# First norm by batch, k and q by chunk, output by halves, in the last pair of a gated graph network with attention

**Profiler page.** The page is one execution under the profiler, slowest core; times in us unless marked ns, Lnnn a source line. Parts: engine busy times, 40 slices in busy tenths (PEclk is TensorE's granted clock), DMA queues, the critical chain, the costliest instruction groups (busy, mean ns, idle before and its releaser), DMA issues.

```text
span 1342.8 us, 27611 instructions
## 1 busy us (share of the span) xinstructions
PE 1287.5 (96%) x8256; PEld 1079.0 (80%) x8256; DVE 1043.8 (78%) x2699; ACT 905.5 (67%) x2219; POOL 412.0 (31%) x391
## 2 busy tenths in 40 slices
PE   6989999999999999999999999999999999999976
PEld 5768878888888888888888888888888888888754
DVE  5457868878787887878778887887878778777877
ACT  4447667676667767667775767767666776777665
POOL 2232432233233322432243233322432243224301
PEclk9999999999999999999999999999999999999968
DMA  5023343453323444243453224444242454323474
GB/s 163 19 47 75 26 87 61 64 95 50 61 49 67 89 63 78 34 83 57 63 95 60 55 46 78 76 63 89 31 76 56 63 94 63 59 44 49 63 120 42
DMA packets 98979, 88.96 MB, mean 66 GB/s; under 512 B 12652, under 2 KB 98924, under 8 KB 98936
## 3 DMA queue, kind: packets, MB, share of 16 engines
q1 hardware_dynamic: 98936, 88.43, 38.5%
HBM read 20.72 MB, written 8.39 MB: 22 GB/s over the span
## 4 chain that ended last, share of the span: by engine, by line
PE 61%; SPq 12%; issue 7%; DMA 5%; POOL 3%; DVE 3%; ACT 3%; POOLq 0%; DVEq 0%; ACTq 0%
PE gate_bank L564 39%; SPq L486 6%; PE score_bank L564 6%; SPq L533 6%; DMA q_stack<-qT_lo 4%; PE score_bank L689 4%; PE mix_bank L736 3%; PE gate_bank L634 2%; PE mix_bank L564 2%; PE flip_bank L721 1%; PE score_bank L721 1%; DVE x L1022 1%; PE score_bank L651 1%; POOL kept L1156 1%; POOL rstd L1161 1%
## 5 line engine op out<-in xcount | busy, mean ns | idle before, releaser
L1145 POOL TENSOR_TENSOR rhT_lo<-rhT,rhT_hi 128x512 fp32r<-128x512 f32 x96 | 123.2, 1298 | 639.9 <-ACT rhT_hi L768 639.8
L853 ACT ACTIVATE stage<-stage,stat 128x256 f32<-128x256 f32 x496 | 246.6, 500 | 52.4 <-DVE stat L1063 52.0
L1063 DVE CUSTOM_DVE_ANT_0 stage<-score_bank,mask 128x256 f32<-128x256 f32 x496 | 189.0, 420 | 68.7 <-PE score_bank L689 60.0
L564 PE MATMUL gate_bank<-aT_hi,w_hi 128*128 128x512 f32 x576 | 230.4, 400 | 2.0 <-DVE w_lo L920 1.7
L564 PE MATMUL gate_bank<-aT_hi,w_lo 128*128 128x512 f32 x576 | 227.7, 395 | 0.0
L564 PE MATMUL gate_bank<-aT_lo,w_hi 128*128 128x512 f32 x576 | 178.2, 395 | 0.0
L867 ACT ACTIVATE probsT<-stage 128x512 f32<-128x512 f32 x248 | 150.3, 624 | 18.8 <-DVE stage L1076 18.7
L564 PEld LDWEIGHTS gate_bank<-aT_hi,w_hi 128*128 128x128 f32 x576 | 108.3, 188 | 23.5 <-issue 2.1
L564 PEld LDWEIGHTS gate_bank<-aT_lo,w_hi 128*128 128x128 f32 x576 | 107.0, 188 | 24.5
L564 PEld LDWEIGHTS gate_bank<-aT_hi,w_lo 128*128 128x128 f32 x576 | 108.5, 188 | 20.5
L689 PEld LDWEIGHTS score_bank<-k_stack,q_stack 96*128 96x128 f32 x496 | 82.3, 192 | 39.0 <-DMA q_stack<-qT_lo 17.1
(11 more groups left out here) (204 smaller groups left out, 3343.0 us busy)
## 6 DMA issues: line engine op xcount, KB each, us to landing
k_stack<-kT_hi SPq DMA_DIRECT2D x124, 128.0 KB, 3.7
q_stack<-qT_hi SPq DMA_DIRECT2D x124, 128.0 KB, 3.3
xT_in<-xT SPq DMA_DIRECT2D x32, 256.0 KB, 3.8
x_in<-x SPq DMA_DIRECT2D x32, 256.0 KB, 4.1
out<-y SPq DMA_DIRECT2D x32, 256.0 KB, 3.5
k_stack<-kT_lo SPq DMA_DIRECT2D x62, 128.0 KB, 4.0
...
```

The source lines that it names most:

```text
L564: last = nc.tensor.matmul(psum, left_at(left[l], c), right_at(right[r], c), start=(start and n == 0), stop=(stop and n == wanted[-1]), ski ...
L853: nc.scalar.activation(L.neg_scores[:, h % 2, n, :], L.neg_scores[:, h % 2, n, :], ACT.Exp, scale=-1.0, bias=L.stat[b][:, n, 0, h:h + 1], ...
L1063: nc.vector.tensor_tensor_reduce(out=L.neg_scores[:, h % 2, n, :], in0=L.score_bank[h % 2][:, n * N:(n + 1) * N], in1=mask[:, n, :], scale ...
L1145: nc.gpsimd.tensor_tensor(rhT_lo[:, c, :], rhT[:, c, :], rhT_hi[:, c, :].bitcast(f32), ALU.subtract).then_inc(rh_lo_made, 1)
```

**Timings so far.**

- time, median of three runs: 1342.0 us (1341.97 to 1344.4)
- the profiled execution's own time: 1344.55 us
- its span: 1342.8 us
- PE busy over the span: 1287.5 us, 96%
- DVE, ACT, POOL busy: 1043.8 (78%), 905.5 (67%), 412.0 us (31%)

**Computes.**

```python
x = _layernorm(x + gnn(x, adj, adj, w3, u3, w4, w5, u5))          # 32 batches of 256x256
x = _layernorm(x + attention(x, adj, Wq, bq, Wk, bk, Wv, bv, Wo, bo))

# gnn, three steps:
a_in = jnp.einsum('nm,bmd->bnd', in_mat, h)
a_out = jnp.einsum('nm,bmd->bnd', out_mat, h)
av = jnp.concatenate([a_in, a_out], axis=-1)
z = jax.nn.sigmoid(_lin(av, w3_w, w3_b) + _lin(h, u3_w, u3_b))
r = jax.nn.sigmoid(_lin(av, w4_w, w4_b) + _lin(h, u3_w, u3_b))
hv = jnp.tanh(_lin(av, w5_w, w5_b) + _lin(r * h, u5_w, u5_b))
h = (1.0 - z) * h + z * hv

# attention, 8 heads of 32:
scores = jnp.einsum('bqhd,bkhd->bhqk', q, k) / jnp.sqrt(jnp.float32(HD))
scores = scores + (1.0 - adj)[None, None, :, :] * -1000000000.0
attn = jax.nn.softmax(scores, axis=-1)
out = jnp.einsum('bhqk,bkhd->bqhd', attn, v).reshape(b, n, d)
return out @ Wo + bo
```

**Patch.** Only the last pair differs. The sum y1, its statistics and the norm are done once for each batch (y1b, normb, npowb) in place of once for the pair. For the side lane, k and q are no longer two products one after the other in one bank: for each chunk c, k and q of that chunk are two halves of gate bank c (kq), each chunk has its own copy-out (kq_hi, kq_lo), and the stack transfers wait for their chunk alone. The output sum, statistics, norm and store are done by halves of 128 rows (y2h, npowh, norm2h, storeh). All five lists of the last pass are new; the side lane's eight score passes move ahead of most of the main lane's. The lists are shown in part.

```diff
 TENSOR_FINAL = in_order("""
...
-    score:13+1 wl:20 v:21 score:14+1 w:21 wl:21 score:15+1 tri:00+1 score:16+1 t:20 t:21 mix:03+1
-    mix:07+1 score:17+1 vv:10+1 tr:10+1 x1:00 x1:10 k:00 k:10 st:10+1 st:11+1 q:00 q:10 st:12+1 st:13+1
-    o:00+1 st:14+1 st:15+1 ol:00+1 st:16+1 st:17+1 tri:10+1 score:00 score:01 mix:13+1 score:02 score:10
-    score:11 score:03 score:12 score:13 score:04 score:05 mix:17+1 score:06 score:07 score:14 score:15
-    score:16 tr:00 score:17 vv:00 tr:10 o:10+1 ol:10+1 tri:00 st:00 st:01 st:02 st:03 st:10 tri:10 st:11
-    st:04 st:05 st:12 st:13 st:06 st:14 mix:03 st:15 st:07 st:16 vv:10 st:17 mix:07 mix:13 mix:17 o:00
-    ol:00 o:10 ol:10
+    score:13+1 w:21 wl:21 score:14+1 score:15+1 t:20 tri:00+1 score:16+1 t:21 score:17+1 mix:03+1
+    mix:07+1 vv:10+1 tr:10+1 x1:00 kq:00 x1:10 kq:01 st:10+1 k:10 st:11+1 st:12+1 st:13+1 q:10 st:14+1
+    st:15+1 o:00+1 st:16+1 ol:00+1 st:17+1 score:00 score:01 score:02 score:03 tri:10+1 score:04
+    score:05 score:06 mix:13+1 score:07 score:10 score:11 score:12 score:13 mix:17+1 tr:00 score:14
+    score:15 score:16 score:17 vv:00 tr:10 o:10+1 ol:10+1 tri:00 st:00 st:01 vv:10 st:02 st:03 st:10
+    st:04 st:11 st:05 tri:10 st:12 st:06 st:13 st:07 mix:03 st:14 st:15 mix:07 st:16 st:17 mix:13 o:00
+    ol:00 mix:17 o:10 ol:10
 """)
 POOL_FINAL = in_order("""
...
-    kg:20 rh_lo:20 rh_lo:21 kg:21 keep:20 keep:21 npow:20 npow2:00+1 x1_bo:00 x1_bo:10 npow2:10+1
-    npow2:00 npow2:10
+    keep_x:00 keep:20 kg:21 npow2:10+2 keep:21 npowb:20 npowb:21 npow2:00+1 x1_bo:00 npow2:10+1 x1_bo:10
+    npowh:00 npowh:01 npowh:10 npowh:11
 """)
 DMA_FINAL = in_order("""
...
-    mx:00+1 k_sh:10+1 q_sh:10+1 k_st:10+1 k_sh:11+1 q_sh:11+1 q_st:10+1 k_st:11+1 q_st:11+1 store:00+2
-    inv:00+1 mx:10+1 store:10+2 k_sh:00 k_sh:01 q_sh:00 k_sh:10 q_sh:10 k_st:00 q_st:00 q_sh:01 k_st:10
-    q_st:10 k_sh:11 q_sh:11 k_st:01 q_st:01 k_st:11 q_st:11 inv:10+1 store:00+1 mx:00 mx:10 inv:00
-    inv:10 store:10+1 store:00 store:10
+    mx:00+1 k_sh:10+1 q_sh:10+1 k_st:10+1 k_sh:11+1 q_st:10+1 q_sh:11+1 k_st:11+1 q_st:11+1 inv:00+1
+    store:00+2 mx:10+1 q_sh:00 k_sh:00 q_sh:01 k_sh:01 q_st:00 k_st:00 k_sh:10 q_st:01 q_sh:10 k_st:01
+    q_sh:11 k_sh:11 k_st:10 q_st:10 q_st:11 k_st:11 inv:10+1 store:10+2 mx:00 mx:10 store:00+1 inv:00
+    inv:10 store:10+1 storeh:00 storeh:01 storeh:10 storeh:11
 """)
@@ -496,17 +497,26 @@
                         load_pair(j + 1)
                     L, at = lane_of(j, b)
                     if name == "q_sh":
-                        sp.wait_ge(L.q_hi_made, at(1, 0))
+                        if L is side:
+                            sp.wait_ge(L.k_hi_made, c + 1)
+                        else:
+                            sp.wait_ge(L.q_hi_made, at(1, 0))
                         stand_alone(sp)
                         wait_ge(sp, L.flipped, at(HEADS, (c + 1) * HEADS_PER_CHUNK - HEADS - 1))
                         stack(L.q_stack, L.qT, c, Q_PARTS, "hi", L.q_stacked)
...
                     if name == "k_sh":
-                        sp.wait_ge(L.k_hi_made, at(1, 0))
+                        if L is side:
+                            sp.wait_ge(L.k_hi_made, c + 1)
+                        else:
+                            sp.wait_ge(L.k_hi_made, at(1, 0))
                         stand_alone(sp)
                         wait_ge(sp, L.flipped, at(HEADS, (c + 1) * HEADS_PER_CHUNK - HEADS - 1))
                         if L is side:
@@ -514,7 +524,10 @@
                                          k_stack[STACK:STACK + TOPS, c].bitcast(f32)).then_inc(side.minus_set, 16)
...
+                    if name == "storeh":
+
+                        sp.wait_ge(L.out_made, at(1, c))
+                        sp.dma_start(out[j * PAIR + b, c * P:(c + 1) * P, :], y2[b][:, c, :]).then_inc(stored[b], 16)
...
-                wait_ge(sp, stored[b], PAIRS * 16)
+                wait_ge(sp, stored[b], (PAIRS - 1 + C) * 16)
 
         @block.tensor
...
@@ -643,7 +660,10 @@
                 batch, head = at(1, 0), at(HEADS, h)
                 if name == "x1":
                     pe.wait_ge(lo_ready, len(all_weights))
-                    pe.wait_ge(x1_made, nth(j, 1, 0))
+                    if last_pair(j):
+                        pe.wait_ge(x1_made, nth(j, 1, b))
+                    else:
...
+                if name == "kq":
+
+                    pe.wait_ge(L.x1T_lo_made, batch)
+                    for n, weights in enumerate((w_s["wk"], w_s["wq"])):
+                        last = product(L.score_bank[h][:, n * N:(n + 1) * N], weights, L.x1T, columns(h), whole)
+                    last.then_inc(L.k_prod, 1)
...
-                    if h == 0:
+                    if L is side and h < C:
+                        pe.wait_ge(L.k_lo_made, h + 1)
+                    elif h == 0:
                         pe.wait_ge(L.q_lo_made, batch)
...
+                if name == "kq_hi":
+                    act.wait_ge(L.k_prod, h + 1)
+                    for n, (to, bias) in enumerate(((L.kT[0], raw_bias[:, 6, h:h + 1]), (L.qT[0], bias_q[:, h:h + 1]))):
+                        last = nc.scalar.activation(to[:, h, :], L.score_bank[h][:, n * N:(n + 1) * N],
+                                                    ACT.Identity, bias=bias)
+                    last.then_inc(L.k_hi_made, 1)
...
+                if name == "y1b":
+
+                    b = c
+                    dve.wait_ge(h_turned, nth(i, STEPS, s))
+                    dve.wait_ge(x_kept, nth(i, 1, 0))
+                    for n in range(C):
+                        nc.vector.tensor_tensor(y1[:, n, b, :], gate_bank[2 + n][:, b * D:(b + 1) * D], y1[:, n, b, :],
+                                                ALU.add).then_inc(y1_made, 1)
+                    dve.wait_ge(y1_made, nth(i, C, C * b + C - 1))
+                    for n in range(C):
+                        last = nc.vector.bn_stats(stats1[:, n * PAIR + b, :], y1[:, n, b, :])
+                    last.then_inc(stats1_made, 1)
+                    dve.wait_ge(stats1_made, nth(i, 1, b))
+                    stand_alone(dve)
+                    for n in range(C):
+                        last = nc.vector.bn_aggr(mv1[:, n * PAIR + b, :], stats1[:, n * PAIR + b, :])
+                    last.then_inc(mv1_made, 1)
+                    dve.wait_ge(mv1_made, nth(i, 1, b))
+                    nc.vector.tensor_scalar(var1[:, b * C:(b + 1) * C],
+                                            mv1[:].rearrange("p (n b) k -> p b n k", b=PAIR)[:, b, :, 1], EPS, None,
+                                            ALU.add).then_inc(var1_made, 1)
+                if name == "normb":
+
+                    b = c
+                    wait_ge(dve, main.x1_turned, nth(i, PAIR, -1))
+                    dve.wait_ge(x1_bo_made, nth(i, PAIR, -1))
+                    dve.wait_ge(rstd1_made, nth(i, 1, b))
+                    for n in range(C):
+                        last = nc.vector.tensor_scalar(x1[:, n, b, :], y1[:, n, b, :],
+                                                       mv1[:, n * PAIR + b, 0:1], rstd1[:, b * C + n:b * C + n + 1],
+                                                       ALU.subtract, ALU.mult)
+                    last.then_inc(x1_made, 1)
...
+                if name == "kq_lo":
+                    dve.wait_ge(L.k_hi_made, h + 1)
+                    for n, (to, bias) in enumerate(((L.kT, raw_bias[:, 6, h:h + 1]), (L.qT, bias_q[:, h:h + 1]))):
+                        last = nc.vector.scalar_tensor_tensor(
+                            out=to[1][:, h, :], in0=L.score_bank[h][:, n * N:(n + 1) * N], scalar=bias,
+                            in1=to[0][:, h, :].bitcast(f32), op0=ALU.add, op1=ALU.subtract)
+                    last.then_inc(L.k_lo_made, 1)
...
+                if name == "y2h":
+
+                    n = h
+                    dve.wait_ge(L.o_prod, batch)
+                    dve.wait_ge(x1_bo_made, nth(j, PAIR, b))
+                    wait_ge(dve, stored[b], j * 16)
+                    nc.vector.tensor_tensor(y2[b][:, n, :], L.mix_bank[:, n * D:(n + 1) * D], x1_bo[b][:, n, :],
+                                            ALU.add).then_inc(L.y2_made, 1)
+                    dve.wait_ge(L.y2_made, at(1, n))
+                    nc.vector.bn_stats(stats2[b][:, n, :], y2[b][:, n, :]).then_inc(L.stats2_made, 1)
+                    dve.wait_ge(L.stats2_made, at(1, n))
+                    stand_alone(dve)
+                    nc.vector.bn_aggr(mv2[b][:, n, :], stats2[b][:, n, :]).then_inc(L.mv2_made, 1)
+                    dve.wait_ge(L.mv2_made, at(1, n))
+                    nc.vector.tensor_scalar(var2[b][:, n:n + 1], mv2[b][:, n, 1:2], EPS, None,
+                                            ALU.add).then_inc(L.var2_made, 1)
+                if name == "norm2h":
+                    dve.wait_ge(L.rstd2_made, at(1, h))
```

(113 more changed lines are left out.)

21 lines of the change are left out of this document (1 added, 20 removed).

**After the run.** The edit hardly moved the run time (+0.29%).

The changed kernel takes 1347.57 us (median of 12 runs, 1344.17 to 1349.55); the kernel before took 1343.54 us in 12 runs beside them (1341.97 to 1346.30). The ratio is 1.0029, 95% interval 1.0020 to 1.0037: slower by 2.7 to 5.0 us, where 3.7 us less was forecast. The profiled execution took 1349.01 us, its span is 1347.2 us.

A forecast was written before the change was run, and what follows sets the result against it. The prediction took the matmul engine to be without gaps up to about 1268 us and one chain to set the end after it. Gains of 1.8 + 1.6 + 0.3, 3.7 us, gave 1338.3 us, range 1334.8 to 1341.8.

The forecast's parts named there:

- Its work does not change, so the change can act only on the last 75 us: Matmul engine up to about 1268 us: no gaps and unchanged work, so only the last 75 us could move.
- The norm by batch, 1.5 us gained: Sum and norm ahead of k and q: half of each leaves the path of batch 00, about 1.5 us gained.
- the first stack transfer 1.8 us sooner: Sync queue: first stack transfer issued near 1279.4 in place of 1281.16 us, all 26 transfers moving by 1.8 us.
- chunk 0 and 1 of the side lane near 1291 and 1296 us: Side lane scores: may start near 1291 and 1296 us where they started at 1294.63 and 1302.98.
- Row sums and the final inverse transfers should come 3 to 4 us earlier.: End of the last pair's attention: row sums and final inverse transfers, issued from 1321.08 us, should come 3 to 4 us earlier.
- the term of 1.6 us: Middle term of the forecast sum, beside 1.8 us for the earlier transfers and 0.3 us for the output by halves.
- the main lane's first chunk would be complete with transfer 24 instead of 18: Sync queue, reordered stack transfers: the main lane's first chunk comes later, with transfer 24 instead of 18; no size in us.
- taking side lane heads as soon as they land: Scalar and vector engines, 1290 to 1300 us: would have heads to work on, where they were busy 5.14 and 7.09 us.
- The rival named in the prediction: Main lane waits for late transfers, its eight heads run alone: end unmoved or at 1343.5 us; chance of slower 0.09.
- The output by halves, 0.3 us gained: Output at the end of the last pair: done by halves, saves perhaps 0.3 us, more small instructions taking some back.

**Why the prediction was wrong.**

The measured outcome, 0.29% slower, comes from the new order of the lists. The main cause is the order of the gated part of the last pass: with that part alone back in its old order the changed kernel took 1.0001 of the time before, in place of 1.0029. A second order costs as well: with the side lane finished before the main lane in the lists the changed kernel took 1.0011. With both it took 0.9982, that is 2.4 us below the kernel before. The passes were the split ones in all of these. Put into the old lists alone the split passes took 1.0009 (1.0000 to 1.0019), so they cost 0.2% at most and bring nothing there.

In what follows, the last step's transpose is the first transpose of the third gated step of the last pair, where its attention begins (1267.10 us before, 1269.95 us after), and the tail is the time from it to the end: 75.70 us before, 77.25 us after.

**"Its work does not change, so the change can act only on the last 75 us".** This step failed first. The work before 1268 us is the same, its order in the last pass is not, and the sum had no term for it. From the transpose of step two of the pair before to the last step's transpose, profiles of the six kernels with the old order measure 101.60 to 101.63 us, those of the four with the new one 102.35 to 102.42: 0.8 us, in which the sum y1 comes later. In the profile after, the matmul engine waits 1.08 us for the vector engine's work on a head of the pair before (`stat`) just ahead of that transpose, where it had no such wait before. (Nor had it "no gaps" before: from 40 to 1268 us it was busy for 1205.9 of 1228 us.) In execution times the cost is larger. Three pairs of kernels with the split passes that differ in this order alone give 0.28%, 0.21% and 0.29%, a fourth without the split passes 0.07%. The average of the four is 0.21% or 2.9 us, each uncertain by about 0.14% (the average by 0.07%). So the traces show a good quarter of what the times show. Where the other 1 to 3 us go is open.

A rival for them is the clock. In five of the ten profiles the granted clock of the matmul engine fell near 175 us, where all kernels run the same instructions. Against the kernel before, the matmuls behind that stretch came 1.8 to 2.7 us later in these five, and at most 0.6 us later in the other four. It fell in three profiles of four with the new order and in two of six with the old one, which by itself tells nothing. But each profiled execution is also one of the 10 to 12 timed ones of its kernel. With the old order the two in which the clock fell were the slowest of their kernels (1344.52 against a median of 1342.32 us, 1347.80 against 1345.54). With the new order the one in which it did not fall was the fastest of twelve (1343.70 against 1344.76); of the three in which it fell, two were the third slowest of twelve and the fifth of ten, and one, of the kernel that gave only 0.07%, the slowest of eleven. That would fit a fall that comes more often in some kernels than in others. It is not shown, and no run tells how an order in the last pass could bring it about.

**The norm by batch, 1.5 us gained; the first stack transfer 1.8 us sooner; chunk 0 and 1 of the side lane near 1291 and 1296 us.** The mechanism holds. Behind the last step's transpose x1 came 1.36 us sooner, the first transfer 2.8 us, the side lane's two chunks 3.5 and 6.5 us. The last stack transfer was issued only 1.4 us sooner (29.33 in place of 30.71 us behind the transpose). These need the new queue order: with the splits in the old lists the first transfer was issued only 0.3 us sooner, since a store of the batch before stands ahead of it, and that kernel took 1.0009.

**"Row sums and the final inverse transfers should come 3 to 4 us earlier."** This is the term of 1.6 us that turned round: they came 1.65 us later. The prediction saw that the main lane's first chunk would be complete with transfer 24 instead of 18, and gave it no term. It counted on the scalar and vector engines taking side lane heads as soon as they land. The engines work down fixed lists, and in these the side lane's last three exps stand behind six of the main lane's eight heads, the copy of its inverse rows behind all eight. The main lane's first scores came 4.1 us later than before, so the scalar engine first stood idle (2.61 us) and then did both. The chain that ended last shows it. Before, it went through the side lane's last stack transfer; after, it goes through the main lane's, then through the exps of both lanes to the copy. Before:

```profile
1296.52 6.42 DMA aT_lo<-h_lo
1302.98 1.22 PE gate_bank L689 x4
...
1314.88 0.62 SPq L525
1315.50 0.06 issue
1315.60 0.57 SPq L533
```

After:

```profile
1297.99 7.18 DMA q_stack<-qT_lo
1305.22 0.81 PE score_bank L717 x2
...
1317.30 0.98 ACT r_tanh L887 x4
1318.28 1.48 ACT stage L887 x6
1319.76 0.27 ACT kept L796
```

The side lane's eight inverse transfers came 1.65 us later, the main lane's queue behind them, and the output was scaled 1.8 us later (66.83 against 65.01 us behind the transpose). With the old gated order and only the lane order in the lists changed, the side lane's transfers moved up from 49.44 to 40.92 us and the ratio fell from 1.0001 to 0.9982.

The rival named in the prediction, the main lane with its late transfers running alone, had the right sign. It allowed 1.5 us (1343.5 in place of 1342.0 us), and the tail did grow by 1.55 us, but the whole time by 4. Its heads did not run alone, they held the side lane's last steps back. How much of the tail is the late chunk itself and how much the lane order is not settled. A swap of transfers that brought the main lane's first scores 1.3 us sooner shortened the tail of its profile from 76.35 to 74.17 us, as much as finishing the side lane first did (74.74). Its time moved by less than can be measured (0.9995 against 1.0001), while that of the other fell by 0.19%.

**The output by halves, 0.3 us gained.** The number is right by luck: from the scaling of the main lane's output to the end it took 10.69 us before and 10.42 after, but a larger gain was in part lost again. The matmul engine had idled 3.96 us ahead of the last product, which then ran at 1.2 GHz for 2.95 us in the chain that ends last:

```profile
1336.78 0.70 DVE stage L1154
1337.50 0.64 ACT oT_hi L796
1338.19 2.95 PE mix_bank L581 x12
```

In the kernel with the new gated part and the side lane first the same 12 matmuls ran at the full clock and took 1.95 us, and from the scaling to the end it was 9.42 us, 1.3 us less than before. The Trainium skill, page "TensorE: Matmul & The Clock Gate", section "HAM oscillation — how this bites in real kernels", tells of a loop in which the wait for a transfer behind each short group of matmuls throttles the engine again, so that the next group starts at the low clock. The trace agrees for this one product, behind its 3.96 us of idle time. The fall near 175 us is another case, since there it was a single wait of 2.17 us in a dense stretch.

Of the profiled difference of 4.4 us, 2.1 lie ahead of all that the change touches, 0.8 in the gated part, 1.55 in the tail. The 2.1 are 2.3 near 175 us and 0.5 at the start of the program, less about 0.7 that the kernel before lost near 31 us. Such falls of the clock came with both orders, so these 2.1 us are not shown to be the change's.
